# A transformer block pair on eight cores: two expert weights issued ahead of the bias table, and the table loaded in eight chained pieces

## The chip, the cores and the metric

The kernel runs on the 8 cores of one Trainium2 chip, each core with its own sequence (batch of 8), no exchange between cores. The metric is the device time in microseconds of the slowest core. A core has TensorE (PE in the profile; PEld is its weight load), VectorE (DVE), ScalarE (ACT), GpSimd (POOL) and SyncE (SP); SP here only issues DMAs. 16 DMA engines serve a core.

## What is computed

Per core x is [256, 128]. The first layer is causal attention over ctx with 16 heads of 8 and a feed-forward of fp8 numbers; the second is attention with a bias that depends on the distance of query and key, and a mixture of 8 experts of which 2 count. Cut to that:

```python
x = x + tanh(g_xattn[0]) * causal_attention(layernorm(x), ctx)              # 16 heads of 8
x = x + tanh(g_ffn[0]) * fp8_linear(layernorm(x), weight, weight_scale, bias)
q, k, v = layernorm(x) @ wq, ctx @ wk, ctx @ wv
bias[h, t, s] = rel_bias[bucket(s - t), h]
w = softmax(q @ k.T + bias)                                                  # per head
x = x + tanh(g_xattn[1]) * (w @ v) @ wo
z = layernorm(x)
gates = softmax(top2(z @ wg))
x = x + tanh(g_ffn[1]) * sum_e gates[e] * (silu(z @ w1[e]) * (z @ w3[e]))    # w1, w3: [8, 128, 128]
```

## The kernel before

The 256 tokens are two tiles of 128 (c = 0, 1). Every engine has one program of its own, and a list of tokens written out by hand (TOKENS) sets the order on each: an engine goes through the list and takes the items that are its own, so all engines work in the order of that list, and each item waits on semaphores for what it reads. F is the first pass of the scores (their maxima, M), G the second, E the exponential on ScalarE, W the mask in layer 0 and the multiplication by the exponential of the bias in layer 1, V the product with the values. W of layer 1 is on GpSimd (L570) or on VectorE (L842), for eight pairs of heads u = 0 to 7 in each of the two token tiles. GpSimd's order in the first tile is u = 0, 2, 5, 4, 6, 7, VectorE's 1, 3; then GpSimd takes u = 1, 2, 3, 7, 6 of the second tile and VectorE 0, 5, 4.

The bias is a table by distance: TensorE makes dist, [16 heads, 512 distances], SP stores it in DRAM (bias_by_distance, 32 KB), and loads it back spread out as ebias [128, 16, 384], so that each partition holds its own shifted row: 3 MB in all, rows of 1536 bytes. It depends on dist, which is ready at about 22 us. W of pair u reads ebias of the heads 2u and 2u + 1, and waits for the semaphore of the piece that holds them.

w1_s and w3_s are the experts' weights, 512 KB each in rows of 512 bytes; TensorE reads them at L1088 (h1) and L1094 (h3), at the end of the kernel.

All of this is loaded through SP, one queue, in program order: first the small tensors (x, the relative biases, ctx transposed, wk, wv, the one-hot of the buckets, the fp8 weight, gates, wq, wo, wg), which need no wait; then a wait for dist, its store, a wait for the store's landing, the table in four pieces of four heads each (NG = 4, HG = 4), back to back, w1, w3; then the two output stores, which wait for y. (A helper, load, records every one as line L367.) ScalarE issues the two loads of ctx. The engines' instructions too come through DMA, on queues of their own (q8 and q14 in the profile, kind "instruction").

Of the kernel before, what the change touches and what calls it, by code (L numbers as in the profile page):

```python
# [18 lines left out]
S, D, H = 256, 128, 16  # L19
DH = D // H  # L20
P = 128
NT = S // P
# [5 lines left out]
HG = 4  # L28
NG = H // HG
NP = H // 2  # L30
# [5 lines left out]
W = NT * S - P  # L36
WARM = 8
DECODE_STEPS = 7

# [115 lines left out]
def banks():  # L157
# [12 lines left out]

TOTAL = dict(
    ldx0=16, ldx1=16, ldn0=16, ldn1=16, ldt=16, ldrel=16, ldonehot=16, ldgates=32, ldw8=48, ldwk=16, ldwv=16, ldwq=16, ldwo=16,
    ldwg=16, ldw1=16, ldw3=16, distw=16, table0=16, table1=16, table2=16, table3=16, outw=16 * NT, warm=1, blank=5, filled=5, ident=6,
)


def gated_two_layer_kernel(nc, x, ctx_n, ctx_t, g_x, g_f, w8, w8s, b8, wq, wk, wv, wo, rel, wg, w1, w3,
# [5 lines left out]
    dist_d = nc.dram_tensor("bias_by_distance", [H, 2 * S], f32).ap()  # L183

    with ExitStack() as ctx:
# [3 lines left out]
        sems = {n: ctx.enter_context(nc.semaphore(n)) for n in list(TOTAL) + list(MADE)}  # L189
# [5 lines left out]
        scratch, blank = sb("scratch", [P, NT]), sb("blank", [P, 512], bf16)  # L195
# [51 lines left out]
        def done(kind, *at_):  # L247

            return sems[counter(kind, *at_)], STEPS.get(kind, 1) * PLACE[(kind, *at_)]
# [114 lines left out]
        @block.sync  # L364
        def _(sp):
            def load(dst, src, sem):
                sp.dma_start(dst, src).then_inc(sems[sem], 16)  # L367

            for c in range(NT):
                load(x_s[:, c, :], x[tokens(c), :], f"ldx{c}")  # L370
            load(relT[:, :], rel, "ldrel")
            load(ctxt[:, :], ctx_t, "ldt")
            load(wk_s[:, :], wk, "ldwk")
            load(wv_s[:, :], wv, "ldwv")
            load(onehot_s[:, :], onehot, "ldonehot")
            load(w8u[:, :], w8.bitcast(u8), "ldw8")
            load(g_s[:, 0:2], g_x.partition_broadcast(P), "ldgates")
            load(g_s[:, 2:4], g_f.partition_broadcast(P), "ldgates")
            load(w8s_s[:, :], w8s.partition_broadcast(P), "ldw8")
            load(b8_s[:, :], b8.partition_broadcast(P), "ldw8")  # L380
            load(wq_s[:, :], wq, "ldwq")
            load(wo_s[:, :], wo, "ldwo")
            load(wg_s[:, :], wg, "ldwg")
            sp.wait_ge(*done("dist"))
            load(dist_d, dist[:, :], "distw")
            sp.wait_ge(sems["distw"], TOTAL["distw"])
            for g in range(NG):
                spread = bass.AP(dist_d.tensor, HG * g * 2 * S, [[1, P], [2 * S, HG], [1, W]])
                load(ebias[:, HG * g:HG * (g + 1), :], spread, f"table{g}")
            load(w1_s[:, :, :], w1.rearrange("e i o -> i e o"), "ldw1")  # L390
            load(w3_s[:, :, :], w3.rearrange("e i o -> i e o"), "ldw3")

            for c in range(NT):
                sp.wait_ge(*done("y", c))
                load(out[tokens(c), :], y[:, c, :], "outw")
            sp.wait_ge(sems["outw"], TOTAL["outw"])
# [82 lines left out]
        def _(pool):  # L479
# [48 lines left out]
            for item in ORDER:  # L528
# [26 lines left out]
                elif kind == "qlow":  # L555
                    layer, c = at_
                    pool.wait_ge(*done("qmid", layer, c))
                    signal(pool.tensor_tensor(qx[layer][:, rows(c), Q_LOW, :], rq[layer][:, rows(c), :], qx[layer][:, rows(c), 3, :],
                                              ALU.subtract), *item)
                elif kind == "W" and at_[0] == 0:  # L560
                    layer, c, u = at_
                    pool.wait_ge(*done("E", *at_))
                    pu = probs[0, 0][:, u] if c == 0 else probs[0, 1][:, u, :, 1, :]
                    signal(pool.affine_select(out=pu, in_=pu, compare_op=ALU.is_ge, fill=0.0, base=0,  # L564
                                              pattern=[[0, HG if c == 0 else 2], [1, P]], channel_multiplier=-1), *item)
                elif kind == "W":
                    layer, c, u = at_
                    pool.wait_ge(sems[f"table{u // 2}"], TOTAL["table0"])
                    pool.wait_ge(*done("E", *at_))
                    signal(pool.tensor_tensor(probs[1, c][:, u], probs[1, c][:, u], bias_of(c, u), ALU.mult), *item)  # L570
                elif kind == "x1b":
                    c, = at_
                    pool.wait_ge(*done("x1", c))
                    pool.wait_ge(*done("consts"))
                    signal(pool.tensor_tensor(x1b[:, c, :], x1[:, c, :], b8g[:, :], ALU.add), *item)
                elif kind == "fp8":
                    c, i = at_
                    pool.wait_ge(*done("fp8", c, i - 1))
                    signal(pool.tensor_tensor((yq if i == 3 else qz)[:, c, :], yq[:, c, :], mg[:, c, :], ALU.add if i == 3 else ALU.subtract), *item)
                elif kind == "rs3":  # L580
                    c, i = at_
                    one = slice(c, c + 1)
                    if i == 0:
                        pool.wait_ge(*done("pow", 3, c))
                        signal(pool.tensor_scalar(rs[3][:, one], rh[:, one], 2.0, None, ALU.mult), *item)
                    elif i == 1:
                        pool.wait_ge(*done("rs3", c, 0))
                        pool.wait_ge(*done("consts"))
                        signal(pool.tensor_scalar(rsq[:, one], rs[3][:, one], half[:, 0:1], None, ALU.mult), *item)
                    elif i == 2:  # L590
                        pool.wait_ge(*done("rs3", c, 1))
                        signal(pool.tensor_tensor(rsq[:, one], rsq[:, one], rs[3][:, one], ALU.mult), *item)
                elif kind == "nmr":
                    c, = at_
                    one = slice(c, c + 1)
                    pool.wait_ge(*done("lgs", c, 1))
                    pool.wait_ge(*done("rs3", c, 0))
                    signal(pool.tensor_tensor(nmr[:, one], nm1[:, one], rs[3][:, one], ALU.mult), *item)
                elif kind == "dg":
                    c, t = at_  # L600
                    pool.wait_ge(*done("gk", c))
                    for j in range(4):
                        signal(pool.tensor_scalar(diag[:, c, t, j, :], idf[:, :], gk[:, c, 4 * t + j:4 * t + j + 1], None, ALU.mult), *item)

        @block.vector
        def _(dve):
# [193 lines left out]
            for item in ORDER:  # L800
# [35 lines left out]
                    signal(v.tensor_scalar(d0[:, c, :], x_s[:, c, :], mv[0][:, c, 0:1], None, ALU.subtract), kind, c)  # L836
                elif kind == "W":
                    layer, c, u = at_
                    dve.wait_ge(sems[f"table{u // 2}"], TOTAL["table0"])
                    dve.wait_ge(*done("E", *at_))  # L840
                    scores = bank("G", *at_)[:, :].rearrange("p (a b t) -> p a b t", a=2, b=NT)
                    signal(v.tensor_tensor(probs[1, c][:, u], scores, bias_of(c, u), ALU.mult), *item)  # L842
# [349 lines left out]
```

## Time and profile before

| | |
|---|---|
| device time, median of 2 runs | 71.19 us (71.17 to 71.21) |
| profiled execution, its own time | 71.13 us |
| its span, slowest core (5) | 69.3 us |
| spans of the 8 cores | 67.4 to 69.3 us |
| granted TensorE clock | 1.0 in the slowest core, 0.997 to 1.0 in all |
| busy in core 5: PE, DVE, ACT, POOL | 59.8, 56.2, 48.5, 38.2 us |
| DMA | 5.30 MB, mean 76 GB/s |

The profile is of one execution, and shows the slowest core; other cores are asked for by number. Times are microseconds from the span's start. The span runs from the first to the last instruction, and 1.8 us of the execution's own time lie around it. TensorE is busy for 86% of the span, but its busy time is pipelined and isn't a measure of its peak. "Issue" in the chain is time in which an engine waited for nothing that the profile shows. In the DMA queues' rows the share is that of 16 engines over the stretch asked for; a stretch of 0.03 us that holds one long packet's start thus shows a share over 100%.

### The profile page before, as it was taken

What the parts mean: (1) busy time and instruction counts of PE and PEld (TensorE: products, weight loads), DVE (VectorE), ACT (ScalarE), POOL (GpSimd) and SP (SyncE); (2) the same over time, 40 slices, a digit from 0 to 9 for tenths busy, and PEclk for the clock granted to TensorE, in tenths of its full rate; (3) what the DMA queues carried; (4) which work ended last, traced back from release to release, by engine and by line L of the source; (5) the groups of instructions that cost most, each with busy time, mean ns of one, the idle gap of its engine ahead of it and who ended that gap; (6) DMA issues with size and microseconds to landing.
All of it is one profiled execution on the core that took longest, in us unless ns stands there. A gap on an engine that the chain in (4) does not pass through costs nothing.

```text
span 69.3 us, 2021 instructions; the slowest of 8 cores (67.4 to 69.3 us)
## 1 busy us (share of the span) xinstructions
PE 59.8 (86%) x647; PEld 39.3 (57%) x647; DVE 56.2 (81%) x174; ACT 48.5 (70%) x116; POOL 38.2 (55%) x79
## 2 busy tenths in 40 slices
PE   1999859999999979967788999997499999999950
PEld 0347637866575656545465677675384656577640
DVE  4889999999979996889999999978039699979620
ACT  0995959999688984399949869778166734998500
POOL 6976229775698480433519469989957610450000
PEclk9999999999999999999999999999999999999999
DMA  0552320000000009799799999930000000000101
GB/s 0 146 166 41 70 47 0 9 0 0 0 0 14 24 4 167 97 189 246 167 218 248 232 248 251 279 87 9 0 9 0 0 0 0 0 5 9 38 0 38
DMA packets 6762, 5.30 MB, mean 76 GB/s; under 512 B 1072, under 2 KB 6704, under 8 KB 6752
## 3 DMA queue, kind: packets, MB, share of 16 engines
q1 hardware_dynamic: 6464, 5.04, 33.1%
q10 hardware_dynamic: 288, 0.13, 0.7%
q8 instruction: 6, 0.10, 0.5%
q14 instruction: 4, 0.03, 0.2%
HBM read 5.01 MB, written 0.16 MB: 75 GB/s over the span
## 4 chain that ended last, share of the span: by engine, by line
PE 61%; DVE 22%; issue 7%; ACT 4%; POOL 2%; DVEq 0%; ACTq 0%
PE pO L989 9%; PE pE L970 6%; PE pO L1103 6%; PE pS L947 5%; DVE qx L736 3%; PE pC L1088 3%; PE pS L1088 3%; PE pS L945 3%; PE pE L1094 2%; PE pC L1094 2%; PE pC L957 2%; ACT kS L401 2%; PE pC L998 2%; PE pS L937 2%; PE pC L918 2%
## 5 line engine op out<-in xcount | busy, mean ns | idle before, releaser
L736 DVE TENSOR_REDUCE qx<-pS 128x2 bf16<-128x512 f32 (+1 forms) x28 | 18.7, 689 | 1.0 <-PE pS L947 0.4
L475 ACT ACTIVATE probs<-pE 128x512 f32<-128x512 f32 x23 | 13.0, 594 | 3.6 <-PE pE L970 3.2
L570 POOL TENSOR_TENSOR probs<-probs,ebias 128x512 f32<-128x512 f32 x11 | 13.7, 1267 | 1.8 <-ACT probs L475 1.8
L989 PE MATMUL pO<-probs,vals 128*9 128x128 f32 x224 | 8.9, 274 | 1.4 <-issue 1.4
L970 PE MATMUL pE<-qB,kS 128*128 128x128 bf16 x96 | 8.6, 219 | 0.1
L970 PEld LDWEIGHTS pE<-qB,kS 128*128 128x128 bf16 x96 | 6.3, 98 | 2.3 <-ACT probs L475 1.1
L564 POOL TENSOR_SCALAR_AFFINE_SELECT probs<-probs 128x256 f32<-128x256 f32 (+1 forms) x12 | 5.8, 493 | 3.2 <-ACT probs L475 3.0
L989 PEld LDWEIGHTS pO<-probs,vals 128*9 128x9 f32 x224 | 4.7, 89 | 4.3 <-issue 3.5
L947 PE MATMUL pS<-kS,qA 128*128 128x256 bf16 x32 | 5.9, 271 | 0.4 <-DVE qx L736 0.2
L401 ACT ACTIVATE diag<-idf,gk 128x128 f32<-128x128 f32 x16 | 4.9, 387 | 1.2 <-DVE gk L777 1.2
L1103 PEld LDWEIGHTS pO<-ev,diag 128*128 128x128 f32 x32 | 4.1, 191 | 1.7 <-issue 1.2
L1110 PE MATMUL pO<-blank 128*128 128x512 bf16 x8 | 3.6, 631 | 1.4 <-POOL blank L484 1.4
L401 ACT ACTIVATE kS<-pC 64x512 bf16<-64x512 bf16 x8 | 4.6, 584 | 0.1
L543 POOL TENSOR_SCALAR rs<-mv 128x1 f32<-128x1 f32 x4 | 1.0, 245 | 6.2 <-DVE mv L649 6.2
L1103 PE MATMUL pO<-ev,diag 128*128 128x128 f32 x32 | 4.3, 277 | 0.0
L957 PE MATMUL pC<-idb,qx 128*128 128x128 bf16 x32 | 4.3, 219 | 0.0
L538 POOL TENSOR_TENSOR rs<-rs,minus_half 128x1 f32<-128x1 f32 x6 | 3.5, 584 | 0.8 <-DVE rs L652 0.5
L401 ACT ACTIVATE qB<-pC 128x256 bf16<-128x256 bf16 x10 | 3.6, 374 | 0.0
L842 DVE TENSOR_TENSOR probs<-pE,ebias 128x512 f32<-128x512 f32 x5 | 3.3, 684 | 0.0
L998 PE MATMUL pC<-idf,o 128*128 128x128 f32 x16 | 3.3, 288 | 0.0
L947 PEld LDWEIGHTS pS<-kS,qA 128*128 128x128 bf16 x32 | 2.1, 96 | 1.9 <-issue 0.7
L401 ACT ACTIVATE o<-pO 128x256 f32<-128x256 f32 x5 | 1.9, 382 | 1.8 <-PE pO L989 1.8
(197 smaller groups left out, 145.1 us busy)
## 6 DMA issues: line engine op xcount, KB each, us to landing
ebias<-bias_by_distance SPq DMA_DIRECT2D x4, 768.0 KB, 13.3
w_s<-w SPq DMA_DIRECT2D x2, 512.0 KB, 18.9
ctxn<-ctx_n ACTq DMA_DIRECT2D x2, 64.0 KB, 2.9
x_s<-x SPq DMA_DIRECT2D x2, 64.0 KB, 2.7
ctxt<-ctx_t SPq DMA_DIRECT2D x1, 128.0 KB, 3.2
out<-y SPq DMA_DIRECT2D x2, 64.0 KB, 1.6
wk_s<-wk SPq DMA_DIRECT2D x1, 64.0 KB, 3.0
wv_s<-wv SPq DMA_DIRECT2D x1, 64.0 KB, 2.9
```

The costliest lines, as they stand in the source:

```text
L401: nc.scalar.activation(dst, src, ACT.Copy, scale=scale).then_inc(sems[counter(kind, *at_)], 1)
L475: nc.scalar.activation(dst, bank("G", *at_)[:, :], ACT.Exp, scale=1.0 if layer else SCALE).then_inc(sems[counter(*item)], 1)
L564: signal(pool.affine_select(out=pu, in_=pu, compare_op=ALU.is_ge, fill=0.0, base=0, pattern=[[0, HG if c == 0 else 2], [1, P]], channel_mu ...
L570: signal(pool.tensor_tensor(probs[1, c][:, u], probs[1, c][:, u], bias_of(c, u), ALU.mult), *item)
L736: signal(v.tensor_reduce(dst, bank("F", layer, c, u)[:, :].rearrange("p (n k) -> p n k", n=len(hs)), AX.X, ALU.max, negate=True), "M", lay ...
L947: last = mm(dst[:, j * S:(j + 1) * S], q[:, u, :], k[:, h, :], start=True, stop=True)
L957: last = tr(dst[:, a * P:(a + 1) * P], stack_of(qx[layer], c * H + HG * g + 2 * a), idb[:, :])
L970: last = mm(dst[:, (2 * j + kb) * P:(2 * j + kb + 1) * P], k[:, h, tokens(kb)], q[:, u, :], start=True, stop=True)
L989: last = mm(psum["O", 0][32 * j:32 * j + DH + 1, g * P:(g + 1) * P], vals[layer][:, kb, HG * g + j, :], src, start=(kb == 0), stop=(kb == ...
L998: last = tr(dst[:, a * P:(a + 1) * P], o[layer][:, c, hf, a * P:(a + 1) * P], idf[:, :])
L1088: signal(mm(bank(*item)[:, :], x3T[:, tokens(c)], w1_s[:, 4 * t:4 * t + 4, :].rearrange("p e d -> p (e d)"), start=True, stop=True), *item)
L1103: last = mm(psum["O", 0][:, 0:D], diag[:, c, t, j, :], ev[:, c, t, j * D:(j + 1) * D], start=(t == 0 and j == 0), stop=(t == 1 and j == 3))
```

## The change

w1 and w3 are issued directly behind the small loads, before the wait for dist. The table comes in eight pieces (NP = 8) of two heads, 384 KB each, each with a semaphore of its own; from the third on SP waits, before it issues a piece, until the piece two ahead has landed (AHEAD = 2). The multiplications by the table wait for the piece of their own pair.

```diff
--- before.py
+++ after.py
@@ -36,6 +36,7 @@
 W = NT * S - P
 WARM = 8
 DECODE_STEPS = 7
+AHEAD = 2
 
 
 
@@ -170,7 +171,8 @@
 
 TOTAL = dict(
     ldx0=16, ldx1=16, ldn0=16, ldn1=16, ldt=16, ldrel=16, ldonehot=16, ldgates=32, ldw8=48, ldwk=16, ldwv=16, ldwq=16, ldwo=16,
-    ldwg=16, ldw1=16, ldw3=16, distw=16, table0=16, table1=16, table2=16, table3=16, outw=16 * NT, warm=1, blank=5, filled=5, ident=6,
+    ldwg=16, ldw1=16, ldw3=16, distw=16, outw=16 * NT, warm=1, blank=5, filled=5, ident=6,
+    **{f"table{u}": 16 for u in range(NP)},
 )
 
 
@@ -381,14 +383,16 @@
             load(wq_s[:, :], wq, "ldwq")
             load(wo_s[:, :], wo, "ldwo")
             load(wg_s[:, :], wg, "ldwg")
+            load(w1_s[:, :, :], w1.rearrange("e i o -> i e o"), "ldw1")
+            load(w3_s[:, :, :], w3.rearrange("e i o -> i e o"), "ldw3")
             sp.wait_ge(*done("dist"))
             load(dist_d, dist[:, :], "distw")
             sp.wait_ge(sems["distw"], TOTAL["distw"])
-            for g in range(NG):
-                spread = bass.AP(dist_d.tensor, HG * g * 2 * S, [[1, P], [2 * S, HG], [1, W]])
-                load(ebias[:, HG * g:HG * (g + 1), :], spread, f"table{g}")
-            load(w1_s[:, :, :], w1.rearrange("e i o -> i e o"), "ldw1")
-            load(w3_s[:, :, :], w3.rearrange("e i o -> i e o"), "ldw3")
+            for u in range(NP):
+                if u >= AHEAD:
+                    sp.wait_ge(sems[f"table{u - AHEAD}"], TOTAL["table0"])
+                spread = bass.AP(dist_d.tensor, 2 * u * 2 * S, [[1, P], [2 * S, 2], [1, W]])
+                load(ebias[:, 2 * u:2 * u + 2, :], spread, f"table{u}")
 
             for c in range(NT):
                 sp.wait_ge(*done("y", c))
@@ -565,7 +569,7 @@
                                               pattern=[[0, HG if c == 0 else 2], [1, P]], channel_multiplier=-1), *item)
                 elif kind == "W":
                     layer, c, u = at_
-                    pool.wait_ge(sems[f"table{u // 2}"], TOTAL["table0"])
+                    pool.wait_ge(sems[f"table{u}"], TOTAL["table0"])
                     pool.wait_ge(*done("E", *at_))
                     signal(pool.tensor_tensor(probs[1, c][:, u], probs[1, c][:, u], bias_of(c, u), ALU.mult), *item)
                 elif kind == "x1b":
@@ -836,7 +840,7 @@
                     signal(v.tensor_scalar(d0[:, c, :], x_s[:, c, :], mv[0][:, c, 0:1], None, ALU.subtract), kind, c)
                 elif kind == "W":
                     layer, c, u = at_
-                    dve.wait_ge(sems[f"table{u // 2}"], TOTAL["table0"])
+                    dve.wait_ge(sems[f"table{u}"], TOTAL["table0"])
                     dve.wait_ge(*done("E", *at_))
                     scores = bank("G", *at_)[:, :].rearrange("p (a b t) -> p a b t", a=2, b=NT)
                     signal(v.tensor_tensor(probs[1, c][:, u], scores, bias_of(c, u), ALU.mult), *item)
```

The order of SP's instructions, from the last small load to the output; before:

```order
L367 DMA wg_s<-wg 128x8
L367 DMA bias_by_distance<-dist 16x512 [waits dist_act]
L367 DMA ebias<-bias_by_distance 128x4x384 [waits distw]
L367 DMA ebias<-bias_by_distance 128x4x384 x3
L367 DMA w_s<-w 128x8x128 x2
L367 DMA out<-y 128x128 [waits y_dve] x2
```

and with the change:

```order
L369 DMA wg_s<-wg 128x8
L369 DMA w_s<-w 128x8x128 x2
L369 DMA bias_by_distance<-dist 16x512 [waits dist_act]
L369 DMA ebias<-bias_by_distance 128x2x384 [waits distw]
L369 DMA ebias<-bias_by_distance 128x2x384
L369 DMA ebias<-bias_by_distance 128x2x384 [waits table0]
L369 DMA ebias<-bias_by_distance 128x2x384 [waits table1]
L369 DMA ebias<-bias_by_distance 128x2x384 [waits table2]
L369 DMA ebias<-bias_by_distance 128x2x384 [waits table3]
L369 DMA ebias<-bias_by_distance 128x2x384 [waits table4]
L369 DMA ebias<-bias_by_distance 128x2x384 [waits table5]
L369 DMA out<-y 128x128 [waits y_dve] x2
```

The two loads of w_s (w1_s and w3_s) have moved from behind the table to ahead of the store of dist, and six of the eight loads of the table have a wait of their own.

GpSimd's multiplications by the table (probs<-probs,ebias), the eleven of layer 1, with what they wait for; before:

```order
L570 TENSOR_TENSOR probs<-probs,ebias 128x512 [waits E_act,table0]
L570 TENSOR_TENSOR probs<-probs,ebias 128x512 [waits E_act,table1]
L570 TENSOR_TENSOR probs<-probs,ebias 128x512 [waits E_act,table2] x2
L570 TENSOR_TENSOR probs<-probs,ebias 128x512 [waits E_act,table3] x2
L570 TENSOR_TENSOR probs<-probs,ebias 128x512 [waits E_act,table0]
L570 TENSOR_TENSOR probs<-probs,ebias 128x512 [waits E_act,table1] x2
L570 TENSOR_TENSOR probs<-probs,ebias 128x512 [waits E_act,table3]
L538 TENSOR_TENSOR rh<-rh,minus_half 128x1 [waits x3s_dve]
L570 TENSOR_TENSOR probs<-probs,ebias 128x512 [waits E_act,table3]
```

and with the change:

```order
L574 TENSOR_TENSOR probs<-probs,ebias 128x512 [waits E_act,table0]
L574 TENSOR_TENSOR probs<-probs,ebias 128x512 [waits E_act,table2]
L574 TENSOR_TENSOR probs<-probs,ebias 128x512 [waits E_act,table5]
L574 TENSOR_TENSOR probs<-probs,ebias 128x512 [waits E_act,table4]
L574 TENSOR_TENSOR probs<-probs,ebias 128x512 [waits E_act,table6]
L574 TENSOR_TENSOR probs<-probs,ebias 128x512 [waits E_act,table7]
L574 TENSOR_TENSOR probs<-probs,ebias 128x512 [waits E_act,table1]
L574 TENSOR_TENSOR probs<-probs,ebias 128x512 [waits E_act,table2]
L574 TENSOR_TENSOR probs<-probs,ebias 128x512 [waits E_act,table3]
L574 TENSOR_TENSOR probs<-probs,ebias 128x512 [waits E_act,table7]
L542 TENSOR_TENSOR rh<-rh,minus_half 128x1 [waits x3s_dve]
L574 TENSOR_TENSOR probs<-probs,ebias 128x512 [waits E_act,table6]
```

Their order is the same; each now waits for its own pair's piece, table7 being the last, where the last before was table3.

## Rows read from the trace of the kernel before

**Rows 1.** The spans and granted clocks of four of the eight cores
```profile
core 0: 69.1 us, clock 1.000
...
core 4: 68.0 us, clock 0.997
core 5: 69.3 us, clock 1.000
core 6: 68.0 us, clock 1.000
```

**Rows 2.** Chain that ended last, core 5, 46 to 53: start us, us, what
```profile
48.11 1.39 issue
```

**Rows 3.** The same chain in core 0
```profile
47.57 1.67 issue
```

**Rows 4.** The same chain in core 6
```profile
48.13 0.02 issue
```

**Rows 5.** DMA queues, core 5, 46.80 to 46.83: packets, MB, share of 16 engines
```profile
q8 instruction: 1, 0.02, 239.8%
```

**Rows 6.** DMA queues, core 6, 45.37 to 45.40
```profile
q8 instruction: 1, 0.02, 231.7%
```

**Rows 7.** DMA queues, core 4, 44.81 to 44.84
```profile
q8 instruction: 1, 0.02, 243.5%
```

**Rows 8.** The tiles w1_s, w3_s (w_s) in core 5: ns, first and last start
```profile
L1088 PE MATMUL pC<-w_s,x3T x4: 592/592/697, 52.2 to 53.6; 128*128 128x512 f32 x4
...
L367 SPq DMA_DIRECT2D w_s<-w x2: 1210/5742/10274, 27.1 to 28.4; - x2
...
DMA to landing us min/median/max: 18.6/18.9/19.2
```

**Rows 9.** The same tiles in core 4
```profile
L367 SPq DMA_DIRECT2D w_s<-w x2: 1035/5624/10212, 26.5 to 27.5; - x2
...
DMA to landing us min/median/max: 17.9/18.2/18.5
```

**Rows 10.** Windows of core 5: busy us of each engine, clock, DMA share, GB/s
```profile
10.00:15.00 5.00, 4.77 (x63) 3.44 (x61) 4.86 (x11) 4.85 (x14) 4.16 (x8) 1.00 0.01 3
26.00:29.00 3.00, 2.92 (x47) 1.91 (x47) 2.17 (x10) 1.02 (x3) 0.81 (x2) 1.00 1.10 153
26.00:42.50 16.50, 14.24 (x179) 9.56 (x179) 14.89 (x44) 12.10 (x29) 7.63 (x13) 1.00 0.99 203
42.60:45.60 3.00, 2.93 (x45) 2.05 (x43) 2.81 (x8) 2.12 (x5) 3.00 (x3) 1.00 0.93 257
```

**Rows 11.** Timeline of SP, core 5: start us, us, operation
```profile
7.36 0.43 SPq L367 DMA_DIRECT2D wg_s<-wg  x1
22.27 0.33 SPq L367 DMA_DIRECT2D bias_by_distance<-dist  x1
...
27.12 11.53 SPq L367 DMA_DIRECT2D w_s<-w  x2
```

**Rows 12.** DMA issues of core 5: KB each, us to landing
```profile
bias_by_distance<-dist SPq DMA_DIRECT2D x1, 32.0 KB, 2.1
```

**Rows 13.** The tile ebias, core 5: the table's four loads
```profile
L367 SPq DMA_DIRECT2D ebias<-bias_by_distance x4: 382/506/1190, 24.4 to 25.9; - x4
...
DMA to landing us min/median/max: 8.1/13.3/16.7
```

**Rows 14.** Timeline of GpSimd (POOL), core 5, 36.5 to 48
```profile
41.07 4.95 POOL L570 TENSOR_TENSOR probs<-probs,ebias 128x512 f32<-128x512 f32 x4 [0.55 <-ACT probs L475]
46.28 2.50 POOL L570 TENSOR_TENSOR probs<-probs,ebias 128x512 f32<-128x512 f32 x2 [0.26 <-ACT probs L475]
```

**Rows 15.** DMA queues, core 5, 13.56 to 13.59
```profile
q8 instruction: 1, 0.02, 192.1%
```

**Rows 16.** DMA queues, core 5, 22.10 to 22.13
```profile
q8 instruction: 1, 0.02, 190.8%
```

**Rows 17.** DMA queues, core 5, 51.91 to 51.94
```profile
q8 instruction: 1, 0.02, 255.4%
```

## The prediction

> **What bounds the kernel now.** I read the spans of the cores first. The slowest core, 5, takes 69.3 us at a granted clock of 1.0; cores 4 and 6, on its own die, take 68.0 with the same work, and core 0 takes 69.1 [rows 1]. So on some cores something of more than a microsecond is lost that others don't lose, and the kernel is timed on the slowest. The chain of the work that ended last says where: in core 5 it runs on TensorE, and between 48.11 and 49.50 it holds 1.39 us of "issue", time in which the engine waited for nothing that the profile shows; core 0 has 1.67 us at the same place of the program, core 6 has 0.02 [rows 2 to 4]. Take the stall away and core 5 is at 69.3 - 1.39 = 67.9 and core 0 at 69.1 - 1.67 = 67.4: the span of the neighbours within 0.1, and the least that any core shows (the spans run from 67.4 to 69.3).
>
> The DMA view says what the stall is. TensorE's instructions come in packets of 16 KB on a queue of their own (q8). In core 5 such a packet starts at 46.8 and takes 1.15 us (239.8% of 16 engines over 0.03 us, so 2.398 x 16 x 0.03), and TensorE goes on at 49.50, 2.7 us after the packet's start. In core 6 the same packet starts at 45.4, in core 4 at 44.8, and neither loses that time [rows 5 to 7]. 45.4 + 2.7 = 48.1 is just when TensorE needs it. So the rule that I read from these rows is: stall = packet's start + 2.7 - 48.1, and nothing if that is negative. The packet is late where the DMA engines are still busy: w3, the last transfer of the long run of loads, lands at 28.4 + 19.2 = 47.6 in core 5 and at 27.5 + 18.5 = 46.0 in core 4 [rows 8, 9]. From 26 to 42.5 the DMA share is 0.99, and from 42.6 to 45.6, when it is w1 and w3 that move, 0.93 [rows 10].
>
> The Trainium skill (Runtime: NRT & Kernel Launch, Instruction fetch mechanics) says that an engine's instructions are refilled in 16 KiB blocks while it runs on the block before, and that the crossing is mostly hidden. The trace agrees on the block size; here one crossing of core 5 was not hidden, with 1.39 us. By that page alone the change would give nothing, and the sum would stay at 71.1.
>
> **The change part by part.**
>
> *w1 and w3 move ahead.* SP's last small load begins at 7.36 and takes 0.43 us [rows 11], so w1 is issued at 7.8 and w3 right behind. Between 10 and 15 us the DMA engines are idle (share 0.01) [rows 10]. The two tensors are 2 x 512 KB, 1.05 MB; at the 257 GB/s at which they moved before [rows 10] that is 4.1 us, at the slowest rate of the rows, 153 GB/s, 6.9 us. They start when the small loads are through, about 10, and land between 14 and 17. Nobody reads them before 52.2 [rows 8]. SP may be held by a full queue as it was for 11.53 us in the row of w_s [rows 11], but behind it stands only the store of dist, at 22.3 us [rows 11]; even the full 11.53 us end at 19.4. Cost: 0. The cover could fail in one way: a TensorE instruction packet starts at 13.6, in the middle of this new traffic. The next one starts at 22.1, and packet starts follow a crossing into a new block by 2.4 us (the stall's end, 49.50, to 51.9) [rows 2, 15 to 17], so the block is needed at 19.7. The packet could start as late as 19.7 - 2.7 = 17.0, the end of the slow case. Cost: 0.
>
> *What leaves the late traffic.* After 42.6 nothing is queued behind the table. In core 4 the packet started at 44.8 even with w1 and w3 moving. I take that start for every core: 0.6 us before the last start that doesn't stall (45.4). Gain: 1.39 us in core 5, which brings it to the 68.0 of cores 4 and 6 (the chain may hand back 0.1). The bounds are nothing, if the packet stays late, and 1.67 us, core 0's stall.
>
> *The table in eight pieces, two in flight.* Before, SP issued four pieces of 768 KB back to back, from 24.4 to 25.9, and they landed 8.1 to 16.7 us after their issues [rows 13], so the first at 32.5 and the last at 42.6. The last six of eight half-pieces thus took 10.1 us, 1.7 us each. Now each piece is 384 KB (393 KB in thousands), and SP issues it when the piece two ahead has landed. Three things are new.
>
> (a) Eight issues for four: 4 x 0.5 us (the median of the row) on SP, which has nothing else to do. Cost 0. Behind SP's waits stand only the later pieces and the output stores at 64 us.
>
> (b) The round trip. The trace before has no load chained to a landing, so I bound it. A small transfer (dist, 32 KB) takes 2.1 us from issue to landing [rows 12]. A piece that is issued at the landing of the one two ahead takes at least 2.1 us plus its own transfer, and two pieces land in that time. With 257 GB/s a transfer takes 1.5 us, so (2.1 + 1.5)/2 = 1.8 us a piece; with the mean rate of 203 GB/s 1.9 us and 2.0 us a piece; with 153 GB/s, the rate of the slow first microseconds, the transfer itself is the bound, 2.6 us. I take 2.0, since the mean rate covers the same 3 MB on the same engines with all eight cores at it. The first two pieces are the bytes of the old first one and land by 32.5; the last lands at 32.5 + 6 x 2.0 = 44.5 (1.8: 43.3; 2.6: 48.1).
>
> (c) Who waits. GpSimd multiplies heads' pairs 0, 2, 5, 4, 6, 7; the last four are the group of four from 41.07 that takes 4.95 us, one every 1.24 us [rows 14]. So piece 5 is needed at 41.1 and lands at 32.5 + 4 x 2.0 = 40.5, and piece 7 is needed at 44.8 and lands at 44.5. It is hidden, but by only 0.3 us; GpSimd has another 0.26 us behind it [rows 14]. If that cover is gone, every microsecond goes to GpSimd, to TensorE's value matmuls that wait for it, and to the end. DVE's units use pieces 1 and 3, earlier ones. Cost taken: 0; bounds 0 and 48.1 - 44.8 - 0.3 = 3.0 us.
>
> **Sum.** Against the profiled execution's own 71.1 us (span 69.3 and 1.8 around it): 71.1 - 1.3 (to the 68.0 of its neighbours) = **69.8 us**. The median of the runs shown, 71.19, is 0.1 above the profiled run, so 69.8 is 1.9 to 2.0% less.
>
> **The rivals.**
>
> *A. The packet stays late: 71.1 us.* For it: the start varies by 2 us between cores that queued the same bytes. The Trainium skill (DMA: Bandwidth & Descriptors, Queues, rings and completion order) says that a DMA engine serves its queues in turn, a packet at a time; then a deep queue of SP's would not hold back q8 for microseconds, its cause would be another, and the sum would stay at 71.1. Against it: the packet starts 1.2 us before w3 lands in core 4 and 0.8 us before in core 5, so start and end of the traffic move together, and with the table landed at 44.5 nothing is in its way from then on.
>
> *B. The last pieces come a little late: 70.4 us.* With 2.2 us a piece piece 7 lands at 45.7, 0.9 us after its need; less the 0.3 us of slack that is 0.6 us on 69.8. For it: a landing is that of the slowest of 16 engines, and the others idle until the next piece comes. Against: that idling leaves memory bandwidth to the slow ones.
>
> *C. The chain of pieces becomes the bound: 72.8 us, slower.* With 2.6 us a piece, piece 5 lands at 42.9 against 41.1 and piece 7 at 48.1 against 44.8; GpSimd is 3.0 us late and TensorE with it: 69.8 + 3.0 = 72.8. It passes the time before from 1.6 us of lateness, a last landing at 46.4, which is 2.3 us a piece. For it: 153 GB/s is what the rows show at the start of this very transfer. Against: the rate before rose after it, to 1.7 us a half-piece.
>
> **How the numbers follow.** Forecast 62%, A 12%, B 18%, C 8%. The range runs from 69.4 (71.1 less core 0's stall of 1.67) to 71.1 (A, and B up to 1.3 us): it leaves out C and a few per cent at each end. About 2% is what a measurement of this kernel tells from no change; 2% below 71.19 is 69.77, right at the forecast, so a little over half of the forecast's chance counts as faster: faster 36%, within 2% 57%, slower (above 72.6) 7%.
>
> **What would show it.** w1 and w3 land by 17 us; SP issues eight pieces some 2 us apart and the last lands near 44.5; q8's packet starts before 45.4 in every core and no chain has an "issue" above 0.2 us near 48; cores 4 to 7 end at 68.0 and cores 0 to 3 at 67.4. It is wrong if the stall is there with idle DMA engines (A), or if GpSimd's multiplications show an idle time ahead of them that ends with a landing of the table (B, C).

## The result and the profile after

The changed kernel is slower: 74.11 us median (73.11 to 75.75, 11 executions) against 71.23 us (70.34 to 73.09, 10 executions) of the kernel before beside it. The ratio is 1.0385, with a 95% interval of 1.031 to 1.046. It leaves out executions in which one die (four of the cores) fell behind the other, which a few late cores bring about by themselves here; the medians of all executions give 1.040. The prediction, 69.8 with a range to 71.1, was wrong.

The profiled execution took 72.58 us. Its cores, as in [rows 1]:

```profile
core 0: 68.3 us, clock 1.000
core 1: 67.5 us, clock 1.000
core 2: 68.5 us, clock 1.000
core 3: 67.4 us, clock 1.000
core 4: 67.4 us, clock 1.000
core 5: 68.7 us, clock 1.000
core 6: 68.1 us, clock 1.000
core 7: 70.9 us, clock 1.000
```

The forecast was 67.4 in cores 0 to 3 and 68.0 in cores 4 to 7. Seven cores end between 67.4 and 68.7, at most 1.1 us above it; core 7 alone sets the time. In all 11 other executions at least one core shows a clock of 0.976 or less and a span of 71.4 us or more, while others in the same execution end at 67.4 to 67.7. Which core it is changes from one to the next.

What became of the two loads that moved, and of the table, in the timeline of SP of core 7, as in [rows 11] (start us, us, operation):

```profile
7.81 1.05 SPq L369 DMA_DIRECT2D w_s<-w  x2
21.71 0.34 SPq L369 DMA_DIRECT2D bias_by_distance<-dist  x1
23.87 18.92 SPq L369 DMA_DIRECT2D ebias<-bias_by_distance  x8
```

w1 and w3 are issued by 8.9 and land 6.6 to 7.8 us later, by 16.1. The windows say that they did so in idle DMA time: the share in 10 to 15 went from 0.01 [rows 10] to 0.80, and TensorE was not held up (busy for 4.80 us in core 7, for 4.77 in core 5 before). Columns as in [rows 10]:

```profile
10.00:15.00 5.00, 4.80 (x65) 3.73 (x64) 4.84 (x11) 4.86 (x13) 4.06 (x8) 1.00 0.80 206
26.00:42.50 16.50, 14.20 (x172) 9.72 (x168) 15.05 (x44) 12.29 (x29) 6.22 (x12) 1.00 0.78 141
```

The second row is where it went wrong: in 26 to 42.5 the DMA share fell from 0.99 to 0.78, and the rate from 203 to 141 GB/s. The tile ebias in core 7, as in [rows 13]:

```profile
L369 SPq DMA_DIRECT2D ebias<-bias_by_distance x8: 359/360/760, 23.9 to 42.4; - x8
...
  DMA ebias<-bias_by_distance: 4.2, 2
...
  POOL probs L574: 4.2, 2
  PE pO L993: 3.5, 2
...
DMA to landing us min/median/max: 5.1/5.7/6.4
```

The last piece is issued at 42.4, when the whole table used to be down (42.6). In core 7 the pieces land at 29.6, 30.7, 35.3, 36.3, 41.4, 42.4, 46.5 and 47.5: in pairs 1 us apart, and 5.1 to 5.8 us from pair to pair. GpSimd waited for them 4.2 us in two stretches, and TensorE for GpSimd 3.5 us. Four of the other cores (0, 2, 5 and 6) waited for a piece too, 0.5 to 1.4 us; before, the four loads held nobody up. GpSimd's timeline shows both waits, as in [rows 14]:

```profile
38.67 1.27 POOL L574 TENSOR_TENSOR probs<-probs,ebias 128x512 f32<-128x512 f32 x1 [0.97 <-ACT probs L479]
42.48 2.49 POOL L574 TENSOR_TENSOR probs<-probs,ebias 128x512 f32<-128x512 f32 x2 [2.54 <-DMA ebias<-bias_by_distance]
46.60 7.40 POOL L574 TENSOR_TENSOR probs<-probs,ebias 128x512 f32<-128x512 f32 x6 [1.63 <-DMA ebias<-bias_by_distance]
```

Piece 5 lands at 42.4 and piece 6 at 46.5. Cores that end at 67.4 begin their group of four (pieces 5, 4, 6, 7) at 40.5, one unit every 1.24 us, so they need piece 6 at 43.0. It came 3.5 us late in core 7, and 70.9 - 67.4 is 3.5. The chain of the work that ended last runs through the same place:

```profile
40.40 2.04 issue
...
44.97 1.59 issue
...
46.60 0.97 POOL probs L574
...
47.82 1.28 POOL probs L574
49.10 0.14 issue
49.23 0.62 PE pO L993 x16
```

The two "issue" pieces are GpSimd waiting for pieces 5 and 6. From 49.10 on the chain is TensorE's value matmuls, as before.

### The profile page after: what moved, and what is told of

It is laid out like the page before. It is cut to its first block, busy times and chain, and to the rows that moved or that the text cites. A ratio compares the mean times of both kernels' runs of the same rounds, so it can differ in the third digit from the quotient of the medians.

```text
span 70.9 us, 2025 instructions; the slowest of 8 cores (67.4 to 70.9 us)
## 1 busy us (share of the span) xinstructions
PE 60.1 (85%) x647; PEld 39.9 (56%) x647; DVE 55.8 (79%) x174; ACT 48.5 (68%) x116; POOL 38.2 (54%) x79
## 4 chain that ended last, share of the span: by engine, by line
PE 51%; DVE 16%; issue 12%; POOL 6%; DMA 5%; ACT 5%; SPq 1%; DVEq 0%; POOLq 0%; ACTq 0%
PE pO L993 7%; PE pO L1107 5%; DMA x_s<-x 5%; POOL probs L574 5%; PE pE L974 4%; DVE qx L740 3%; PE pC L1092 3%; PE pS L1092 3%; PE pS L949 2%; PE pE L1098 2%; PE pC L1098 2%; ACT kS L405 2%; PE pS L941 2%; PE pC L1002 2%; PE pS L951 2%
## 5 line engine op out<-in xcount | busy, mean ns | idle before, releaser
L813 DVE COPY qB<-pC 128x256 bf16<-128x256 bf16 x6 | 1.7, 282 | 2.2 <-PE pC L961 2.2
```

## The experiments

In the expectations, theory CHAIN blames the waits between the pieces, and theory EARLY the traffic of w1 and w3 before the table. Each time stands beside the kernel before on the same chip; the kernel before itself has medians of 70.6 to 71.8 us from chip to chip, so gains of runs on different chips aren't compared to less than a microsecond. "Last landing" is that of piece 7 (or of the last load), the range being over the eight cores of the profiled execution.

### The two halves apart

**Early weights alone.** The kernel before, with w1 and w3 moved:

```diff
             load(wg_s[:, :], wg, "ldwg")
+            load(w1_s[:, :, :], w1.rearrange("e i o -> i e o"), "ldw1")
+            load(w3_s[:, :, :], w3.rearrange("e i o -> i e o"), "ldw3")
...
-            load(w1_s[:, :, :], w1.rearrange("e i o -> i e o"), "ldw1")
-            load(w3_s[:, :, :], w3.rearrange("e i o -> i e o"), "ldw3")
```

> Only w1 and w3 moved ahead; the table stays in four pieces, back to back. Theory CHAIN (the waits between the pieces cost: each reissue brings an idle start of the DMA engines, the last pieces land late at GpSimd, TensorE stalls and in some cores its clock falls): here no piece waits, the last lands by 42.6 as before, the TensorE instruction packet is not late, all cores at 67.4 to 68.0, about 69.8 us, 2% under the kernel before. Theory EARLY (the traffic of w1 and w3 between 10 and 16 us does the harm): as slow as the changed kernel, 73 to 74 us.

69.94 us (69.9 to 70.11), the kernel before 71.82 (70.14 to 72.26). The spans are 67.4 to 68.2. In core 3, the slowest, the chain from 46 to 53 is unbroken matmuls:

```profile
49.15 0.45 PE pE L970 x8
49.60 0.01 issue
49.61 0.46 PE pC L1075 x2
```

The stall of 1.39 to 1.67 us [rows 2, 3] is gone in all cores; the instruction packet starts at 42.0 to 43.1 in place of 44.3 to 46.8. The table's loads behave as before (in core 3 they land 8.1 to 16.7 us after issue). The 69.8 us forecast for the whole change is met by this half to 0.15 us, beside a kernel before that was 0.6 us slower on this chip than in the forecast.

**Eight pieces without the chain.** The changed kernel with

```diff
-AHEAD = 2
+AHEAD = 8
```

> The changed kernel with AHEAD = 8, so that no piece waits for another: eight pieces of 384 KB back to back, w1 and w3 early. CHAIN: like the run with four pieces, about 69.8 us, the last piece landing by 42.6. EARLY, or a theory by which the smaller pieces cost as such (more descriptors and semaphores): 73 to 74 us.

70.37 us (69.74 to 70.93), last landing 41.4 to 43.6. Cutting the table in eight costs 0.4 us in the median (GpSimd waits for a piece in two cores, 0.7 and 1.1 us); it isn't what made the kernel slow.

**The chain with late weights.** The changed kernel with w1 and w3 issued behind the table, where they were before.

> The other part alone: eight chained pieces, w1 and w3 behind them as before. CHAIN: pieces as late as in the changed kernel (last landing 43.6 to 47.5), GpSimd waiting 0.5 to 4 us for them, and w1 and w3 landing about 50 to 53, close to their first use at 51 to 52; 74 us or more. EARLY: 71.2 us, like the kernel before.

75.88 us (74.43 to 76.76): the chain is slow without the early weights too, so the blame isn't theirs. How much the chain costs by itself this doesn't say, since the late instruction packet is back too (below). Core 1 took 75.0 us at a mean clock of 0.955, and its windows show something that the prediction left out:

```profile
45.00:50.20 5.20, 1.73 (x30) 1.23 (x30) 2.34 (x4) 1.39 (x3) 2.60 (x3) 1.00 0.92 148
50.20:57.00 6.80, 5.93 (x59) 4.48 (x60) 0.72 (x3) 2.44 (x5) 5.66 (x5) 0.50 0.38 100
57.00:60.00 3.00, 3.00 (x32) 1.42 (x35) 2.31 (x7) 1.79 (x5) 1.88 (x3) 1.00 0.00 0
```

TensorE is busy 1.73 of 5.20 us while GpSimd waits for a piece (2.60 us of idle time ahead of 49.66), and then its granted clock is 0.50, the level of 1.2 GHz, for 6.8 us. Core 3, where no piece came late, shows the stall of the late instruction packet again, and core 4 a longer one with the half clock behind it:

```profile
47.69 1.12 issue
```

```profile
48.36 2.40 issue
50.75 1.04 PE pO L993 x16
```

### How much has to be in flight

**Four ahead:** `AHEAD = 4`.

> The changed kernel with AHEAD = 4: four pieces (1.5 MB) in flight instead of two. CHAIN: a reissue's start lies beside two or three pieces still moving, so the last piece lands at 42 to 43, GpSimd hardly waits, 69.8 to 70.5 us. EARLY: 73 to 74 us.

69.97 us (69.81 to 70.41), last landing 41.6 to 44.1. The last lands up to 1.1 us later than expected, and GpSimd waits up to 1.4 us for a piece.

**Three ahead:** `AHEAD = 3`.

> The changed kernel with AHEAD = 3. Both theories see a cost that falls with what is in flight: between AHEAD 2 (74.1) and AHEAD 4 (70.0), last landing about 43 to 45, some cores late by up to 1 us: 70.3 to 71.5 us, no core with a fallen clock if the stall stays under 2 us.

69.85 us (69.72 to 70.08, 10 executions) against 70.87 (69.83 to 73.97, 19), ratio 0.992 (0.989 to 0.996). Last landing 40.3 to 44.1, 1.8 us a piece, and no core waits for one: this is faster than the 70.3 to 71.5 that was expected.

**Four pieces of 768 KB, each behind the landing of the one two ahead:**

```diff
-            for u in range(NP):
-                if u >= AHEAD:
-                    sp.wait_ge(sems[f"table{u - AHEAD}"], TOTAL["table0"])
+            for g in range(NG):
+                if g >= 2:
+                    sp.wait_ge(sems[f"table{g - 2}"], TOTAL["table0"])
```

> w1 and w3 early, four pieces of 768 KB, each issued when the piece two ahead has landed: as many bytes in flight as with AHEAD = 4 and as few pieces as with AHEAD = 2. If bytes in flight decide: about 70.0 us, last landing 42 to 44. If the number of pieces in flight decides, or every wait costs a fixed start: 72 us or more, last landing 45 or later.

69.86 us (69.75 to 69.98, 10 executions), ratio 0.991 (0.987 to 0.995), last landing 39.9 to 42.4. This has the same wait, two pieces ahead, and each link takes longer (7.9 us from issue to landing, in the median of core 3), but twice as much comes with it.

**One ahead:** `AHEAD = 1`.

> The changed kernel with AHEAD = 1: one piece in flight, the suspected cost at its largest. If a piece alone takes 2.1 us and its own transfer of 1.9 us, 4.0 us, the last of eight lands at 24.4 + 32 = 56; if the slow start is as seen with two in flight, about 4.5 to 5 us a piece, the last lands at 60 to 64. GpSimd's unit of that piece started at 44.8 before, so 12 to 19 us are added to 69.8: 82 to 89 us, with the granted clock at half where TensorE stands idle. If landings did not bound the kernel: 74 us.

82.3 us, the kernel before 70.91. The spans are 76.5 to 80.6 at clocks of 0.934 to 0.957, the last landing 52.1 to 56.3. The tile ebias in core 0:

```profile
L369 SPq DMA_DIRECT2D ebias<-bias_by_distance x8: 359/360/367, 24.6 to 52.7; - x8
...
DMA to landing us min/median/max: 3.2/3.8/4.8
```

A piece that is alone takes 3.5 us (median of all cores); the prediction reckoned 4.0 for each of two in flight. With two in flight it takes 4.6 (the same median, in the changed kernel). So the round trip was reckoned with room to spare for one piece, and what was missing is what two do to each other.

These runs set the bound for this table. 768 KB in flight: too late. 1.15 MB (three pieces) or two loads of 768 KB: on time. The Trainium skill (DMA: Bandwidth & Descriptors, Rules for kernel authors) asks for 1 MiB per DMA where bandwidth matters. No load here was that large, and pieces of 384 KB did as well as those of 768 KB once three were out: what decided was how much was in flight together.

### What makes two pieces in flight slow

The table is read from DRAM in rows of 1.5 KB that begin 4 bytes apart. The next runs change only the source: they read w1, so the bias isn't the reference's.

**Distinct rows, side by side:**

```diff
-                spread = bass.AP(dist_d.tensor, 2 * u * 2 * S, [[1, P], [2 * S, 2], [1, W]])
+                spread = bass.AP(w1.tensor, 0, [[2 * W, P], [W, 2], [1, W]])
```

> The changed kernel, but the eight pieces read w1 (distinct rows, 393 KB for every piece) instead of the overlapping rows of the small table in DRAM, so the bias is not the reference's; same sizes, queues and waits. If the slow start of each piece (5 us from issue to landing, where 4 were reckoned) comes from 128 rows read out of the same few KB: 3.5 to 4 us from issue to landing, last landing about 40, no stall, 70 us. If it is the restart itself or the eight cores' common traffic: 5 us again, 72 to 74 us.

69.9 us. The tile ebias in core 0:

```profile
L369 SPq DMA_DIRECT2D ebias<-w x8: 327/328/433, 24.6 to 37.8; - x8
...
DMA to landing us min/median/max: 3.1/3.6/5.0
```

3.75 us for 4.6 over all cores, 1.96 us a piece, and the last landing at 39.5 to 41.7. So the same chain is harmless with another source (one execution, and the next run is like it).

**Distinct, but not aligned** (`bass.AP(w1.tensor, 1, [[2 * W + 1, P], [W, 2], [1, W]])`) and **the table's own pattern on w1** (`bass.AP(w1.tensor, 2 * u * 2 * S, [[1, P], [2 * S, 2], [1, W]])`):

> As the run with distinct rows of w1, but each row starts 4 bytes off (row step 769 numbers instead of 768): distinct rows, not aligned (the bias is not the reference's). If the overlap is what slows: last landing 40 to 42, 69.9 us, as with aligned rows. If the odd start of the rows slows: last landing 43.5 or later, 72 to 74 us.

> The changed kernel, the pieces read from w1 instead of the table, with the table's own pattern: 128 partitions read rows that start 4 bytes apart out of the same 4 KB (the bias is then not the reference's). If overlapping rows of one small place in DRAM make the start of a piece slow: 5 us from issue to landing again, last landing 43.5 to 47.5, 72 to 74 us. If it was the table's tensor itself, written just before: 4 us, last landing 40 to 41, 69.9 us.

69.71 us for the first and 71.26 for the second, 3.73 and 4.45 us from issue to landing. Alignment shows no effect. But between them two things differ: whether the rows overlap, and the packets. The DMA view of 24 to 48 us says so, first for the unaligned rows in core 1, then for the table's pattern in core 7 (packets and sizes; then queue: packets, MB, share of 16 engines):

```profile
DMA packets 1155, 3.19 MB, mean 133 GB/s; under 512 B 128, under 2 KB 128, under 8 KB 1152
...
q1 hardware_dynamic: 1152, 3.15, 46.2%
```

```profile
DMA packets 2179, 3.19 MB, mean 133 GB/s; under 512 B 128, under 2 KB 2176, under 8 KB 2176
...
q1 hardware_dynamic: 2176, 3.15, 67.8%
```

Rows that touch go as one packet of 3 KB. Two more runs fill the table of two by two, with a repeat as their standard: `[[2 * (W + 64), P], [W + 64, 2], [1, W]]` (distinct, 1.5 KB), `[[1, P], [W, 2], [1, W]]` (overlapping, 3 KB) and the table's pattern again.

> The changed kernel, with the table's pieces read from w1 in rows of 1.5 KB that don't overlap and don't touch (64 elements between them), so the packets are as many as the table's (2176) and no byte is read twice within a piece. The bias is therefore not the reference's. OVERLAP (the 4-byte steps between the rows make the long round trip): median from issue to landing 3.7 to 3.8 us as in the distinct rows of 3 KB, last landings 40 to 41.5, 69.7 to 69.9. PACKETS (the number of packets of 1.5 KB makes it): median 4.3 to 4.6 us, last landings up to 46 to 47, at least one core above 69 us.

> The changed kernel, with the table's pieces read from w1 in rows 4 bytes apart, each of 3 KB in one go, so the rows overlap as the table's do and the packets are half as many (1152). The bias is therefore not the reference's. OVERLAP: median from issue to landing 4.3 to 4.6 us, one core above 69 us. PACKETS: 3.7 to 3.8 us, last landings 40 to 41.5, 69.7 to 69.9.

> The run with w1 read in the table's own pattern (rows of 1.5 KB, 4 bytes apart) once more, on the same chip as the two others, as their common standard. The bias is not the reference's. Both theories: median from issue to landing 4.3 to 4.6 us and a slowest core above 69 us. If it comes out at 3.8, then the difference between the earlier runs was one of chips, and both theories fall.

| source rows | packets | issue to landing, us | last landing, us | time, us |
|---|---|---|---|---|
| distinct (two runs) | 3 KB | 3.75, 3.8 | 39.5 to 41.7 | 69.9, 69.71 |
| distinct | 1.5 KB | 4.25 | 42.0 to 44.3 | 69.77 |
| overlapping (two runs) | 3 KB | 4.4, 4.25 | 41.7 to 45.2 | 69.92, 70.2 |
| overlapping (three runs) | 1.5 KB | 4.5, 4.6, 5.1 | 41.7 to 48.4 | 71.26, 70.22, 74.43 |
| the changed kernel (three runs) | 1.5 KB | 4.8, 4.7, 5.05 | 41.9 to 48.1 | 72.58, 73.51, 74.56 |

(Issue to landing here is the mean over the cores of each core's median, and the time is that of the profiled execution. The last value in each of the last three rows is from a run that is timed further down.) Neither theory holds alone. Against a mean last landing of 40.8, each of the two properties moves it by 2.4 to 2.6 us, and together they move it by 3 to 5; the need, 44.2 to 44.8 by core, lies between. But one and the same kernel came to 4.5, 4.6 and 5.1 us on three chips, so differences of 0.2 us between rows show nothing by themselves. Part of the 4.25 of the distinct rows is the issue itself, which takes 0.54 us there for 0.33 to 0.37 elsewhere. What "overlapping" stands for is wider than the step of 4 bytes: such a piece is also read out of some 4 KB of DRAM in place of 384 KB, and no run tells the two apart. The repeat, with its slowest core at 68.5, missed the 69 that both theories expected: single executions scatter by over a microsecond, so the two questions left were timed in rounds.

> The changed kernel with the table's pieces read from w1 in the table's own pattern (rows of 1.5 KB, 4 bytes apart), now timed in rounds. The bias is not the reference's. PATTERN (rows that overlap and packets of 1.5 KB explain the whole round trip): 73 to 75 us like the changed kernel beside it, within 0.7 us of it. SOURCE (that the table is read from a tensor written 2 us before counts as well): 70 to 72 us, at least 1.5 us under the changed kernel beside it.

> The changed kernel itself on the same chip, as the standard for the run above. Both theories: 73 to 75 us, 3 to 5% over the kernel before, with at least one core above 71 us in nearly every execution. If it is below 72 here, chips differ and the comparison across calls made so far has to be read with that.

w1 in the table's pattern takes 75.46 us (74.43 to 77.33, 5 executions), the changed kernel beside it 74.57 (74.37 to 75.19, 4), the kernel before 71.72. They are 0.9 us apart, a little more than was allowed, but on the side that speaks against SOURCE: that the table has just been written to DRAM isn't needed for the loss.

> The changed kernel with the pieces read from w1 in rows 4 bytes apart, each of 3 KB in one packet, timed in rounds. The bias is not the reference's. OVERLAP ALONE SUFFICES: median above 72 us, at least one core above 70 us in most executions. BOTH NEEDED: median 69.8 to 70.6 us, rarely a core above 69 us, since the last landing of 44.0 to 45.0 is just covered; the packets of 1.5 KB then add the 1 to 2 us that turn it over.

Overlap alone, in packets of 3 KB: 71.67 us (70.2 to 74.87, 12 executions), the kernel before 70.91; ratio 1.001 (0.994 to 1.008). Between the two expectations: four of twelve are below 70.8, and three, all over 73 us, have a core at 0.976 or 0.977. Overlap is enough to lose the gain and to be late in some executions; with packets of 1.5 KB on top, all five timed executions above were late, though on another chip. The small packets alone have one execution, 69.77 us, and weren't timed in rounds.

### The clock

**The changed kernel once more**, to catch a core whose clock falls:

> The changed kernel itself once more, for a trace of a typical run: 73 to 75 us, GpSimd's wait for a piece of the table 3 us or more in the slowest core, TensorE idle behind it; where the idle time is longer than 2.5 us the granted clock is at half for 3.4 us, and that adds about 1 us.

73.51 us; core 2 at 71.8 us and clock 0.976, the others at 67.4 to 68.4 and 1.0. Its pieces 5, 6 and 7 land at 41.7, 45.2 and 47.4. GpSimd waits for each:

```profile
41.76 2.50 POOL L574 TENSOR_TENSOR probs<-probs,ebias 128x512 f32<-128x512 f32 x2 [1.26 <-DMA ebias<-bias_by_distance]
45.30 1.26 POOL L574 TENSOR_TENSOR probs<-probs,ebias 128x512 f32<-128x512 f32 x1 [1.04 <-DMA ebias<-bias_by_distance]
47.49 4.93 POOL L574 TENSOR_TENSOR probs<-probs,ebias 128x512 f32<-128x512 f32 x4 [0.93 <-DMA ebias<-bias_by_distance]
```

```profile
45.90:48.80 2.90, 0.36 (x5) 0.08 (x2) 1.73 (x3) 1.01 (x3) 1.97 (x3) 0.99 0.10 34
48.80:52.20 3.40, 3.30 (x38) 2.39 (x42) 0.72 (x3) 1.17 (x3) 3.40 (x3) 0.51 0.00 0
52.20:56.00 3.80, 3.79 (x50) 2.48 (x43) 2.00 (x6) 2.44 (x7) 2.50 (x4) 1.00 0.02 4
```

The windows below it read: TensorE busy 0.36 of 2.90 us, then 3.4 us at a granted clock of 0.51 (1.2 GHz), then the full 2.4 GHz again. (3.4 us at half make the mean of 71.8 us 0.976, the value that recurs in the executions without a profile.) In the chain the same sixteen value matmuls take 1.04 us in place of the 0.62 of core 7 above:

```profile
48.90 1.04 PE pO L993 x16
49.94 0.54 PE pE L896 x2
50.48 0.43 PE pE L974 x4
```

So this core's 3.8 us over 68.0 are two things. Piece 7 starts its unit at 47.49 where 44.8 was on time: 2.7, less the 0.26 of slack, is 2.4 us late. The remaining 1.4 us are put down to the half clock; from the start of those matmuls to the end this core takes 1.2 us more than core 7 of the first profile (71.8 - 48.90 against 70.9 - 49.23). In that core TensorE did nothing in two stretches of 1.17 and 2.28 us, with 1.73 us of work between; its clock stayed at 1.0, and its loss is lateness alone:

```profile
44.05:45.22 1.17, 0.00 (x0) 0.03 (x1) 0.78 (x3) 0.23 (x1) 0.92 (x1) 1.00 0.68 219
45.22:46.95 1.73, 1.73 (x30) 1.21 (x30) 0.52 (x1) 0.74 (x2) 0.35 (x1) 1.00 0.40 148
46.95:49.23 2.28, 0.00 (x0) 0.03 (x1) 1.37 (x3) 0.65 (x2) 2.28 (x3) 1.00 0.00 1
```

The 2.5 us in the expectation isn't a line that the traces draw. In the run with the weights put back, core 4 idled 2.40 us and its clock fell; core 0 idled 1.30 and 2.53 us with work between and it stayed at 1.0; core 1 idled 1.42 and 3.26 us with work between and it fell.

**TensorE kept busy through the wait.** The repeated matmuls in front of the late ones, with the order's entry `G.1.1.6+2` made `+16` and moved ahead of `V.1.0.3`:

```diff
-... M.1.1.5 V.1.0.3 G.1.1.6+2 OC.1.0.1 ...
+... M.1.1.5 G.1.1.6+16 V.1.0.3 OC.1.0.1 ...
```

> The changed kernel, with 16 idle matmuls of 256 columns (1.8 us) on TensorE ahead of the value matmuls that wait for the late pieces, instead of 2 behind them. Theory CLOCK (most of the loss is that TensorE stands idle and its granted clock then falls to half for some microseconds): no core under 0.99 of clock, and the time falls from 74.1 to 71 to 72.5 us, what the lateness alone leaves. Theory LATE (the late pieces alone make the loss): as slow as the changed kernel, 74 us, or slower by part of the 1.8 us.

73.27 us (71.92, 72.42, 74.11, 75.14), the kernel before 70.87; ratio 1.027 (1.011 to 1.044). The filler costs 2 us by itself (cores that are on time rise from 67.4 and 68.0 to 69.4 and 69.9). In three of four executions no core is below 0.994, yet the slowest core is up to 2.5 us behind the others (72.4 for 69.9). So lateness does harm without any fall of the clock. How much of the loss is clock in the executions without a profile this doesn't tell: the size stays open.

## Why the prediction was wrong

**w1 and w3 early, cost 0: right.** They landed by 17 us in DMA time that was idle, and alone they bring 69.94 us where 69.8 was forecast for the whole. (In the case with the full 11.53 us of a held queue, 7.8 + 11.53 is 19.3 and not 19.4, which changes nothing.)

**The stall of the late instruction packet: right.** Gone with the late weights. The rule read from three packet starts held in both directions: where the weights were put back behind the chain, cores 3 and 7 showed an "issue" of 1.12 and 0.57 us at the old place. Their packets started at 46.1 and 45.7, and TensorE went on 2.7 and 2.6 us later; the stalls are 0.3 to 0.4 us above the rule's, since these cores needed the packet at 47.7 and not at 48.1. Two details were off at no cost: the packet comes as early as 42.0 to 43.1, not 44.8, and spans of 67.4 and 68.0 occur on both dies, not one on each.

The Trainium skill (Runtime: NRT & Kernel Launch, Instruction fetch mechanics) says that crossing into the next 16 KiB block is mostly hidden. With the early weights the trace agrees, as no chain near 48 us has an "issue" above 0.01 us; before, with the DMA engines full, cores 5 and 0 lost 1.39 and 1.67 us at it.

**(a) Eight issues: right**, 0.36 us each, at nobody's cost.

**(b) The round trip: this step failed.** The prediction took (2.1 + 1.9)/2 = 2.0 us a piece. Measured from the second landing to the last, it is 2.5 us in the mean of the eight cores and 2.8 in the slowest ((47.5 - 30.7)/6), above the upper bound of 2.6. The rate was taken from a full queue (203 GB/s) and the latency from a lone small transfer, and their sum, 4.0 us, covers a lone piece (3.5 us). It also gives 2.0 us a piece where distinct rows of w1 are read in packets of 3 KB (1.96 and 1.98 measured). But with two in flight from this table each takes 4.6 us, since its rows overlap and go in small packets. And the kernel is timed on the slowest of eight cores. The mean last landing, 44.96, is only 0.5 us beside the forecast's 44.5, and that is luck: the second piece landed 2.5 us earlier than reckoned (30.0 in the mean, for 32.5), and the six after it took 3 us longer. The spread, 43.6 to 47.5, did the rest.

**(c) Who waits: the cover was reckoned too large.** The prediction spaced the pieces evenly and watched 5 and 7. They come in pairs, so piece 6 comes only 1 us before piece 7 and is needed 1.24 us before it; in core 7 it was piece 6 that was 3.5 us late. The needs were read in core 5, which without its stall runs like those that end at 68.0; those that end at 67.4 need each piece 0.55 us earlier.

**Rival C (8%, 72.8 us) is what happened**, by its own mechanism, with GpSimd waiting for the table and TensorE for GpSimd. Its 72.8 is beside the profiled 72.58, but 1.3 us under the median, and the closeness is in part luck: it has piece 7 3.0 us late in a core that ends at 68.0, where it was piece 6, 3.5 us late, in one that ends at 67.4. What it left out is the clock: TensorE's idle time behind a late piece can be followed by a stretch at 1.2 GHz, and a core at 0.976 or less in all 11 other executions fits that; it took 1.2 to 1.4 us in the core where both could be told apart. Rival A is out: with the late traffic gone the packet starts at 42.4 to 45.0 in the changed kernel, before the 45.4 that was named. B's size was passed.

Still open: why one core gets its pieces later than its neighbour, when both run the same loads; how lateness and clock share the loss in the executions without a profile; what decides whether the clock falls; whether small packets alone are late in rounds; and by what mechanism overlapping rows are slow.

The versions that beat both kernels are three pieces ahead (69.85 us), four chained loads of 768 KB (69.86) and the early weights alone (69.94). They agree within 0.1 us; all have w1 and w3 early, and that is where the gain comes from. Its size is less sure than the forecast's 1.9%: 1.9 us in the medians of the early weights alone, 1.0 us in those of the other two on another chip, where the ratio is 0.991 to 0.992.

## What to carry to other kernels

Where a load waits for an earlier one's landing, the bytes in flight can be the bound: price the link in the slowest core and with the real access pattern, not by the mean rate of a full queue, and take a cover of a few tenths of a microsecond on a time of the slowest of eight cores for none. Check every consumer against the landings as they really group, not against an even spacing. Loads that depend on nothing belong ahead of the first wait: two moved lines gave 1.0 to 1.9 us here, by chip.

## What the runs showed of the hardware that was not expected

- A source read in rows 4 bytes apart, out of a few KB, is slower than one read in distinct rows: 4.25 to 4.4 for 3.75 us per 384 KB with two in flight, in packets of the same size. Packets of 1.5 KB in place of 3 KB cost about as much (4.25). An alignment off by 4 bytes shows no cost (3.73).
- The DMA engines' busy share can rise while the load gets slower: 42.5 to 46.4% of 24 to 48 us, by core, for the 3.15 MB in distinct rows (not aligned, 3 KB), 50.4 to 67.8% for the same bytes in the table's pattern.
- A TensorE that idled 2.5 of 2.9 us came back at half its clock for 3.4 us, and after 3.5 idle of 5.2 us for 6.8 us. Idle stretches of 2.3 and 2.5 us in two other cores left it at the full clock, one of 2.4 us didn't. A unit that started 2.7 us late thus cost 3.8.
- TensorE's instruction packet starts at 44.3 to 46.8 with the loads of w1 and w3 queued behind the table, and at 42.0 to 43.1 without them. TensorE goes on about 2.7 us after the start, and four of eight cores lost 0.8 to 1.7 us by it.
